# Attention and expert kernel: VectorE's queue in the attention loop laid out by a table of slots, and the input statistics taken at the front

### Which function is being tuned?

```
xn = layernorm(x)
Q, K, V = heads(xn @ Wq.T + bq), heads(ctx @ Wk.T + bk), heads(ctx @ Wv.T + bv)
scores = abs(fft(Q) . fft(K)) / sqrt(16)     # complex product over the head's dimension
x = x + (softmax(scores) @ V) @ Wo.T + bo
h = layernorm(x)
x = x + sum of the 2 chosen experts (silu(gate h) * up h, then down) + a shared expert of h
```

### What was edited?

DVE's work in a slot now follows a table. A maximum still comes first in each slot. Products are read in the slot in which PE makes them, o2 before the subtraction of the last slot. The heads of the batch before are normalised in the second slot, right behind o3, where they were normalised in the third slot behind its subtraction. The search for the largest logits goes from the third slot to the fourth. The input statistics of all batches are taken in four groups at the front, with tiles of their own, and no longer two tiles in each of five loop iterations; all of x is loaded ahead of wo and the constants that follow it. POOL computes the coefficients by group too.

```diff
+LN1_GROUPS = [range(0, 1), range(1, 2), range(2, 4), range(4, 8)]
+DVE_ORDER = [("sub",), ("reads", "heads"), ("sub",), ("reads", "search"), ("sub", "reads"), ("reads",), ("sub", "reads"), ("o2", "sub", "f_router")]
...
             load_x(2)
+            load_x(3)
             load_ctx(2)
+            for b in range(4, B):
+                load_x(b)
             sp.dma_start(wo[:, :, :], split_rows("wo")).then_inc(out_w_in, 16)
...
             spread_max(0, 0)
-            load_x(3)
             spread_max(0, 1)
             for b in range(1, B):
-                if b + 3 < B:
-                    load_x(b + 3)
...
+            for n in range(2, len(LN1_GROUPS)):
+                layernorm_1(n)
...
-                    if i == 4 and b + 3 < B:
-                        layernorm_1(b + 3)
...
+            def stats_1(n):
+
+                for b in LN1_GROUPS[n]:
+                    dve.wait_ge(x_in[b], 16)
+                    for t in range(b * ST, b * ST + ST):
+                        nc.vector.bn_stats(ln1_tiles[:, t, :], x1[:, t, :]).then_inc(ln1_bn, 1)
+                dve.wait_ge(ln1_bn, LN1_GROUPS[n].stop * ST)
                 nc.vector.memset(dve_carrier[:, :], 0.0)
+                for b in LN1_GROUPS[n]:
+                    for t in range(b * ST, b * ST + ST):
+                        last = nc.vector.bn_aggr(ln1_mv[:, t, :], ln1_tiles[:, t, :])
+                last.then_inc(ln1_stats, 1)
...
-            stats_1(0)
-            stats_1(1)
+            for n in range(len(LN1_GROUPS) - 1):
+                stats_1(n)
...
             for b in range(-1, B - 1):
                 for i in range(PAIR_SLOTS):
-                    if i == 0:
-                        misc_reads(b - 1, PAIR_SLOTS - 1)
-                    else:
-                        misc_reads(b, i - 1)
                     take_max(b + 1, FIRST_ORDER[i] if b < 0 else i)
                     if i % 4 == 3:
                         turn_max(b + 1, i // 4)
-                    if b >= 0 and i not in LESS_MAX_POOL:
-                        less_max(b, i)
-                    if i == 2 and b > 0:
-                        normalise_heads(b - 1)
-                    if i == 4 and b + 3 < B:
-                        stats_1(b + 3)
+                    for what in DVE_ORDER[i]:
+                        if what == "sub" and b >= 0 and i not in LESS_MAX_POOL:
+                            less_max(b, i)
+                        elif what == "reads":
+                            misc_reads(b, i)
+                        elif what == "heads" and b > 0:
+                            normalise_heads(b - 1)
+                        elif what == "search" and b >= 3:
+                            largest((b - 3) * ST, (b - 2) * ST)
+                        elif (what, b) in misc_at(b, i) or (what, b - 2) in misc_at(b, i):
+                            misc_read_of(what, b if what == "o2" else b - 2)
+                    if (b, i) == (-1, 1):
+                        stats_1(len(LN1_GROUPS) - 1)
                     if (b, i) == (2, 4):
                         strict_order()
-                    if b >= 3 and i == 2:
-                        largest((b - 3) * ST, (b - 2) * ST)
-            misc_reads(B - 2, PAIR_SLOTS - 1)
             largest((B - 4) * ST, SEGMENTS[1][0])
```

More of the change, by code:

```diff
@@ L182, in program @@
         row_number = sb("row_number", [P, 1])
-        minus_half = sb("minus_half", [P, ST])
-        eps_tile = sb("eps_tile", [P, ST])
-        zeros = sb("zeros", [P, 4 * ST])
+        minus_half = sb("minus_half", [P, NT])
+        eps_tile = sb("eps_tile", [P, NT])
+        zeros = sb("zeros", [P, NT])
         dve_carrier = sb("dve_carrier", [P, 1])
@@ L208, in program @@
         ctx_t = sb("ctx_t", [P, 3, KT, S])
[L209 to L213, removed]
+        ln1_tiles = sb("ln1_tiles", [P, NT, 6])
+        ln1_mv = sb("ln1_mv", [P, NT, 2])
+        ln1_var = sb("ln1_var", [P, NT])
+        ln1_rstd = sb("ln1_rstd", [P, NT])
+        ln1_shift = sb("ln1_shift", [P, NT])
+        ln_stats = sb("ln_stats", [P, ST, 6])
+        ln_mv = sb("ln_mv", [P, ST, 2])
+        ln_var = sb("ln_var", [P, ST])
+        ln_rstd = sb("ln_rstd", [P, ST])
+        ln_shift = sb("ln_shift", [P, ST])
         xn = sb("xn", [P, 2, ST, D])
@@ L831, in _, with coefficients, layernorm_1 @@
             nc.gpsimd.memset(v_one[:, :, :, :, HD:HD + 1].rearrange("p a t h n -> p (a t h) n"), 1.0).then_inc(set_up, 1)
[L833 to L848, removed]
+            def coefficients(n, at, mv, var, rstd, shift, stats_sem, link, ready):
+                width = at.stop - at.start
+                pool.wait_ge(stats_sem, n + 1)
+                nc.gpsimd.tensor_tensor(var[:, at], mv[:, at, 1], eps_tile[:, 0:width], ALU.add).then_inc(link, 1)
+                pool.wait_ge(link, n * 3 + 1)
+                nc.gpsimd.tensor_tensor(rstd[:, at], var[:, at], minus_half[:, 0:width], ALU.pow).then_inc(link, 1)
+                pool.wait_ge(link, n * 3 + 2)
+                nc.gpsimd.tensor_tensor(var[:, at], mv[:, at, 0], rstd[:, at], ALU.mult).then_inc(link, 1)
+                pool.wait_ge(link, n * 3 + 3)
+                nc.gpsimd.tensor_tensor(shift[:, at], zeros[:, 0:width], var[:, at], ALU.subtract).then_inc(ready, 1)
+            def layernorm_1(n):
+                at = slice(LN1_GROUPS[n].start * ST, LN1_GROUPS[n].stop * ST)
+                coefficients(n, at, ln1_mv, ln1_var, ln1_rstd, ln1_shift, ln1_stats, ln1_link, ln1_coeff)
             def layernorm_2(b):
@@ L853, in layernorm_2 @@
                     pool.wait_ge(h_ready, b)
-                layernorm(1, b, ln2_stats, ln2_link, ln2_coeff)
+                coefficients(b, slice(0, ST), ln_mv, ln_var, ln_rstd, ln_shift, ln2_stats, ln2_link, ln2_coeff)
             def mask_k(b):
@@ L917, in _ @@
         def _(dve):
[L918 to L922, removed]
-                nc.vector.memset(dve_carrier[:, :], 0.0)
[L924 to L933, removed]
+            def stats_1(n):
[4 more added lines that the diff above has]
+                dve.wait_ge(ln1_bn, LN1_GROUPS[n].stop * ST)
+                nc.vector.memset(dve_carrier[:, :], 0.0)
+                for b in LN1_GROUPS[n]:
+                    for t in range(b * ST, b * ST + ST):
+                        last = nc.vector.bn_aggr(ln1_mv[:, t, :], ln1_tiles[:, t, :])
+                last.then_inc(ln1_stats, 1)
             def less_max(b, i):
@@ L983, in add_residual @@
                 dve.wait_ge(misc_read[m], n + 1)
-                nc.vector.bn_stats(ln_stats[:, 1, t, :], x1[:, at, :]).then_inc(ln2_bn, 1)
+                nc.vector.bn_stats(ln_stats[:, t, :], x1[:, at, :]).then_inc(ln2_bn, 1)
             def stats_2(b):
@@ L991, in stats_2 @@
                 for t in range(ST):
-                    last = nc.vector.bn_aggr(ln_mv[:, 1, t, :], ln_stats[:, 1, t, :])
+                    last = nc.vector.bn_aggr(ln_mv[:, t, :], ln_stats[:, t, :])
                 last.then_inc(ln2_stats, 1)
@@ L1126, in normalise_1 @@
                 act.wait_ge(x_in[b], 16)
-                act.wait_ge(ln1_coeff, b + 1)
+                act.wait_ge(ln1_coeff, next(n for n, group in enumerate(LN1_GROUPS) if b in group) + 1)
                 if b >= 2:
@@ L1130, in normalise_1 @@
                 for t in range(ST):
-                    last = nc.scalar.activation(xn[:, b % 2, t, :], x1[:, b * ST + t, :], ACT.Identity, scale=ln_rstd[:, 0, t:t + 1],
-                                                bias=ln_shift[:, 0, t:t + 1])
+                    at = b * ST + t
+                    last = nc.scalar.activation(xn[:, b % 2, t, :], x1[:, at, :], ACT.Identity, scale=ln1_rstd[:, at:at + 1],
+                                                bias=ln1_shift[:, at:at + 1])
                 last.then_inc(xn_ready, 1)
@@ L1139, in normalise_2 @@
                     at = b * ST + t
-                    last = nc.scalar.activation(h_all[:, at, 0:D], x1[:, at, :], ACT.Identity, scale=ln_rstd[:, 1, t:t + 1],
-                                                bias=ln_shift[:, 1, t:t + 1])
+                    last = nc.scalar.activation(h_all[:, at, 0:D], x1[:, at, :], ACT.Identity, scale=ln_rstd[:, t:t + 1],
+                                                bias=ln_shift[:, t:t + 1])
                 last.then_inc(h_ready, 1)
```

### What does the profiler show before the change?

The page is one execution under the profiler, slowest core; times in us unless marked ns, Lnnn a source line. Parts: engine busy times, 40 slices in busy tenths (PEclk is TensorE's granted clock), DMA queues, the critical chain, the costliest instruction groups (busy, mean ns, idle before and its releaser), DMA issues.

```text
span 378.6 us, 7019 instructions
## 1 busy us (share of the span) xinstructions
PE 322.3 (85%) x2241; PEld 215.3 (57%) x2241; DVE 255.2 (67%) x573; ACT 211.7 (56%) x362; POOL 197.5 (52%) x217
## 2 busy tenths in 40 slices
PE   3698979888997997979879689899899999999850
PEld 2365545555654654545546344665478888888430
DVE  1069798989979979987899776454234444444287
ACT  2425879598787795884766867210045555454300
POOL 3323766547565665482444588727426655666400
PEclk9999999999999999998899779879999999999995
DMA  7203644434640633516512222218445544542196
GB/s 213 88 1 141 198 177 169 156 84 155 223 166 15 214 140 119 153 67 203 199 46 113 111 91 74 90 45 307 141 143 156 163 146 145 151 148 78 37 371 258
DMA packets 37314, 53.87 MB, mean 142 GB/s; under 512 B 7450, under 2 KB 30109, under 8 KB 35232
## 3 DMA queue, kind: packets, MB, share of 16 engines
q1 hardware_dynamic: 33488, 44.77, 35.7%
q0 software_dynamic: 3792, 8.66, 6.7%
HBM read 40.16 MB, written 15.21 MB: 146 GB/s over the span
## 4 chain that ended last, share of the span: by engine, by line
PE 53%; DVE 25%; issue 11%; POOL 4%; ACT 4%; DMA 2%; SPq 1%; DVEq 0%; POOLq 0%; ACTq 0%
PE ps L1218 15%; PE ps L694 11%; DVE neg_max L951 8%; PE ps L715 6%; PE ps L1336 5%; PE ps L1251 4%; PE ps L1363 3%; POOL sorted_rows L532 3%; PE ps L683 3%; DVE o_norm L969 2%; PE ps L1212 2%; DVE w_gu L630 2%; DVE x L599 2%; PE ps L706 1%; DVE z L940 1%
## 5 line engine op out<-in xcount | busy, mean ns | idle before, releaser
L951 DVE TENSOR_REDUCE neg_max<-ps 128x4 f32<-128x1024 f32 x64 | 77.5, 1213 | 26.7 <-PE ps L1363 13.8
L1113 ACT ACTIVATE z<-ps 128x1024 f32<-128x1024 f32 x60 | 61.3, 1022 | 36.9 <-PE ps L1336 35.6
L878 POOL TENSOR_TENSOR z<-z,all_max 128x1024 f32<-128x1024 f32 x22 | 53.9, 2449 | 43.2 <-ACT z L1113 43.1
L1336 PE MATMUL ps<-q_t,k_head 32*128 32x256 f32 x448 | 65.1, 409 | 6.7 <-ACT z L1113 4.3
L572 POOL DMA_INDIRECT y_dram<-xn,ids x47 | 46.2, 984 | 39.8 <-issue 28.9
L1122 ACT ACTIVATE z<-z 128x1024 f32<-128x1024 f32 x60 | 63.1, 1051 | 5.6 <-POOL z L878 3.1
L1363 PE MATMUL ps<-k_head,q_t 32*128 32x512 f32 x224 | 64.9, 656 | 0.0
L1336 PEld LDWEIGHTS ps<-q_t,k_head 32*128 32x128 f32 x448 | 39.3, 188 | 28.3 <-issue 15.1
L940 DVE TENSOR_TENSOR z<-z,all_max 128x1024 f32<-128x1024 f32 x38 | 49.4, 1299 | 0.3 <-ACT z L1113 0.3
L694 PE MATMUL ps<-w_gu,xn_t 128*128 x188 | 48.4, 380 | 0.0
L582 DVE TENSOR_TENSOR k_t<-ps,k_t 128x128 f32<-128x128 f32 x47 | 13.7, 292 | 45.5 <-ACT k_t L649 45.5
(11 more groups left out here) (141 smaller groups left out, 541.0 us busy)
## 6 DMA issues: line engine op xcount, KB each, us to landing
all_max<-max_dram SPq DMA_DIRECT2D x16, 1024.0 KB, 4.7
ctx_t<-sorted_rows SPq DMA_DIRECT2D x47, 136.0 KB, 2.3
w_gu<-y_dram SPq DMA_DIRECT2D x8, 512.0 KB, 7.3
sorted_rows<-clear_tile SPq DMA_DIRECT2D x17, 136.0 KB
x<-in_x SPq DMA_DIRECT2D x8, 256.0 KB, 5.2
ctx_t<-in_ctx_t SPq DMA_DIRECT2D x8, 256.0 KB, 5.4
w_gu<-in_gate SPq DMA_DIRECT2D x4, 512.0 KB, 6.3
w_gu<-in_up SPq DMA_DIRECT2D x4, 512.0 KB, 7.5
```

Source lines behind the costliest of these rows:

```text
L878: nc.gpsimd.tensor_tensor(z_tile(b, u, kt), z_tile(b, u, kt), all_max[:, u // 2, u % 2, :], ALU.add).then_inc(less_max_done[1], 1)
L951: nc.vector.tensor_reduce(neg_max[:, g, 8 * hp:8 * hp + 8].rearrange("p (j t) -> p j t", t=ST)[:, :, t], src.rearrange("p r (m k) -> p (r ...
L1113: nc.scalar.activation(z_tile(b, u, kt), ps_slot[SLOT_AT["t", b, i] % SCORE_SLOTS].rearrange("p r n -> p (r n)"), ACT.Abs).then_inc(abs_do ...
L1336: last = nc.tensor.matmul(dst[:, r, m * S:m * S + S], k_head[at, b % QK, m, g, kt * P:kt * P + P], q_t[at, b % QK, g, :], start=True, stop ...
```

### How long did it take before?

| what | value |
|---|---|
| median of 3 runs | 383.45 us (381.49 to 384.42) |
| the profiled execution: time, span | 380.44 us, 378.6 us |
| busy over the span | PE 322.3 us (85%), DVE 255.2 (67%), ACT 211.7 (56%), POOL 197.5 (52%) |
| busy between 40 and 200 us (eight windows of 20 us added) | PE 139.4, DVE 143.2 |
| chain that ended last, by engine | PE 53%, DVE 25%, issue 11%, POOL 4%, ACT 4% |
| largest groups of DVE | maxima (L951) 64 x 1213 ns, subtractions (L940) 38 x 1299 ns |

### Did it help?

The edit saved 3.5% of the run time.

The kernel after the change took 370.53 us (median of 4 runs, 367.71 to 373.44) against 382.69 us before (4 runs, the three above and one taken beside it). The ratio is 0.9654 with a 95% interval of 0.9579 to 0.9729. The span of the profiled execution fell from 378.6 to 368.4 us, by 10.2 us.

What follows compares the result with a forecast made beforehand. DVE and PE both nearly full, neither the sole bound; idle time from DVE's queue order. Loop -12 us, front +1.5, sum -10.5: 373 us, 8 times in 10 between 365 and 381.

Steps and rivals of the forecast that it cites:

- -12 from the loop: Attention loop: 2.0 us saved per batch over six batches, 12 us in all.
- +1.5 at the front: Front: six moved statistics come to some 5.5 us; DVE's idle time there leaves a charge of 1.5 us.
- the six statistics that were charged there: Front: the other six statistics, some 5.5 us of DVE work, charged at 1.5 us.
- the floors: Loop period: DVE's busy share leaves 23.1 us of 25.8, less 0.9; said to let 2.0 us per batch through.
- the 2.9 that were counted: Loop, per batch: 1.5 us for the heads, 0.9 for the statistics, about 0.5 for o2's early read.
- The heads: Second slot: 2.3 us of work fills DVE's 1.55 us idle gap, costs about 0.7 net; counted 1.5 per batch.
- The early read of o2: Last slot: o2 read before the subtraction; about 0.5 of PE's 1.4 us transpose wait gained per batch.
- the same ring: Loop: PE's 1.4 us wait for o2 and DVE's later wait for PE are two halves, not added to 1.55.
- The statistics: Loop: 0.74 us and a short aggregation, about 0.9 us, leave each of five batches.

### Why the prediction came out right, and which of its terms did not

**The main cause.** DVE's queue, in program order, left DVE idle where PE had much to do and DVE little, and piled DVE's work up where DVE set the pace. In the second slot PE makes two large products and DVE had a maximum and one short read; DVE then waited 1.55 us for the third scores, and only behind them came the third subtraction, the division of the heads (2.3 us with its transposes) and the search for the largest logits (0.7 us). Behind these stood the read of o0, for which PE's next transposes waited 2.18 us in a batch. The change puts the heads into that gap and the search behind the read of o0, into slots where PE sets the pace, and takes the statistics out of those. PE's wait for o0 fell to 0.76 us and the batch's period from 25.83 to 24.39 us. With only the statistics moved the period was still 25.82, and with the search and the read of o2 moved too, but not the heads, it was 25.11. So the heads gave 0.72, and the search some 0.7, if o2's read was worth as little there as in the change (0.01, below). With the statistics alone put back the period was 25.08. The times of the runs that put back one piece of the order (368.6 to 370.8 us) don't separate from the change's; the periods do, and repeat within 0.02 us from batch to batch.

Neither half carries the gain: statistics at the front with the old order gave 0.9907 of the time before (0.9858 to 0.9955), the new order with the statistics in the loop 0.9895 (0.9845 to 0.9945), both together 0.9654 (0.9579 to 0.9729). Whether the whole is more than the sum of the two is not settled by these times, as the kernel before itself read 382.69 us beside the change and 379.2 beside the experiments. In the traces, up to a mark that stands at 155.56 us before and at 149.11 after, the order alone gave 3.5 us and the statistics on top of it 2.9.

**The time was right, in part by luck.** Predicted were 373 us, -12 from the loop and +1.5 at the front; measured were 370.53 us, and in the traces -9.8 us by the loop's last mark and +0.1 at the front. Of the 9.8 us, 1.6 are a stretch of the kernel before at a lower clock (0.67 granted from 170 to 175 us), for which the forecast had no term. That and a front that cost nothing made up for a loop that gave less than forecast. At the front DVE is busy for 4.0 us more, and its idle time covered that; of the six statistics that were charged there, one had stood there before. The 2.0 us per batch that the floors were to let through doesn't follow from them: 25.8 less the 22.2 us worked out from DVE's busy time is 3.6, and 25.8 less PE's 22.5 is 3.3, both more than the 2.9 that were counted. Neither floor was reached. At 24.39 us DVE is nearly full (19.4 of 20 us in a window, 17.8 before), since the 2.44 us that its division takes there (below) count as busy, and PE is busy for 23.0.

**The heads: right in kind, half in size.** The prediction counted 1.5 us per batch net for filling the gap of 1.55 us; put back alone, they cost 0.72. The step that failed is that the heads cost in the second slot what they cost in the third. The division went from 1.15 to 2.44 us there, because POOL's subtraction runs beside it: with that subtraction cut to 8 columns it took 0.69. The third slot's subtraction, which had started 0.36 us behind POOL's masking of K, fell from 1.76 to 1.20 us and returned 0.56 of the 1.29. In the trace the division ends 0.55 us after POOL's subtraction has ended (133.63 against 133.08), as if it had waited for it and then run. The Trainium skill's page "SBUF — State Buffer", in "Who interferes with whom", says that a DVE instruction with two inputs in SBUF contends with a GpSimd instruction that reads SBUF, and in "Summary: rules for kernel authors" that the second one to issue is blocked until the first finishes; the trace agrees, with 0.69 us alone and 2.44 us behind POOL. From the reciprocal to the next maximum the heads took 3.5 us (130.80 to 134.30) instead of the 2.3 that were counted. Nor is their new place the only way to the gain: with the heads in the third slot and the reads of o2 and f_router both ahead of the last slot's subtraction, the period was 24.18 us, less than the change's 24.39. The time of that run, 370.01 us, doesn't separate from the change's.

**The early read of o2: wrong.** The prediction gave it 0.5 us per batch, out of 1.4 us for which PE's transposes waited for it, and called DVE's later wait the other half of the same ring. The 1.4 us was a misreading: of the 10.1 us of waits that it comes from, 8.1 were transposes of h that waited for o0 (1.55 to 2.18 us in each of four batches), and only 2.05 were transposes of xn that waited for o2 (0.68 in each of three). It is the wait for o0 that shrank with the period. With o2 put back behind the subtraction its wait of 0.68 us was back too, and the period was 24.40 us instead of 24.39. The freed PE ran one product further and stopped for the other small bank, whose read, f_router, had stayed behind that subtraction (0.48 us, new in the trace). Nor did o2 close a ring with the gap: with o2 early and the heads back in the third slot DVE waited the same 1.55 us. With f_router early as well it still waited 1.39, mostly for PE's own products between the second and the third scores (3.1 us), which ACT held up by another 0.36.

**The statistics and the search: the sum had one of the two.** The prediction counted 0.9 us in each of five batches for the statistics and left the search out. In the fourth and fifth batch the statistics had been free before: the half batch in which they stood took 11.34 us, and 11.33 after, with the search in their place; PE's products between the read of o0 and the seventh slot's scores pace it (6.2 us in both traces). What they gave there was room, into which the search moved; with the search there, statistics put back cost 0.69 us. In the run with the statistics at the front and the old order they gave 1.4 us outright in the first loop iteration, and 0.3 to 0.4 in the next two.

So the forecast of 2.0 us per batch met 1.44 in a full batch: half of what the heads were to give, and the search's move into the statistics' room. Over the loop 12 us were forecast, and 8.2 came without that stretch.

### What carries over to other kernels?

In a queue that runs in program order, list for each slot what every engine has to do, and move work that nobody waits for at once into the slots where another engine has more to do; here a piece taken out of such a slot gave almost nothing by itself but made room for one that did cost. Before work is moved, look at what POOL runs beside its new place: the division of the heads took 2.44 us beside POOL's subtraction and 0.69 without it. Before a wait is charged to a read, see which product waits: one row of waits, 10.1 us in 7, belonged to two different reads, and the larger part not to the one that was moved. And an early read frees PE only up to the next bank that is still full, so follow the bank order two products on.

### What did the runs show of the hardware that was not expected?

The same idle gap of PE had two outcomes. It stands ahead of the transposes of h, which wait for DVE's read of o0. PE's timeline in the run with only the statistics at the front, and then in the kernel before, at the same place of the fourth batch:

```profile
116.63 0.66 PE L1220 MATMUL ps<-ident,h_all 128*128 128x128 f32 x4 [2.17 <-DVE o_blocks L1025]
117.13 1.87 PE L1226 MATMUL ps<-wv,ctx_t 128*128 128x256 f32 x4
...
118.94 1.22 PE L1371 MATMUL ps<-k_head,q_t 32*128 32x512 f32 x2
```

```profile
118.99 0.66 PE L1212 MATMUL ps<-ident,h_all 128*128 128x128 f32 x4 [2.18 <-DVE o_blocks L1018]
119.48 1.03 PE L1218 MATMUL ps<-wv,ctx_t 128*128 128x256 f32 x4
...
120.45 0.70 PE L1363 MATMUL ps<-k_head,q_t 32*128 32x512 f32 x2
```

After 2.17 us without work the matmuls of the first took up to 1.8 times as long, as at 1.2 instead of 2.4 GHz, with the granted clock at 0.86 in the window from 110 to 120 us; after 2.18 us those of the second kept theirs, at 1.00. The half batch took 12.96 instead of 11.34 us, and in that trace it happened in three batches running; in the kernel before once, between 170.04 and 182.95 us, with the granted clock at 0.67 from 170 to 175 us. In the kernel after, the gap at this place is 0.76 us, and the granted clock from 40 to 160 us is 1.00, as it is in the kernel before. What decides between the two outcomes, and whether the shorter gap guards against the worse one, was not tested.
